# Loops written out and new orders of work in a two-layer attention and mixture-of-experts kernel

**Profile.** One profiled execution on the slowest core, in us unless ns is written; L12 is line 12 of the kernel. 1 busy time (PEld: TensorE's weight loads), 2 busy tenths in 40 slices (PEclk: granted clock), 3 DMA queues, 4 the chain that ended last, 5 costly groups with the idle time before them and its releaser, 6 DMA issues.

```text
span 1148.1 us, 21081 instructions
## 1 busy us (share of the span) xinstructions
PE 984.3 (86%) x5622; PEld 637.3 (56%) x5624; DVE 847.1 (74%) x1872; ACT 610.4 (53%) x1186; POOL 583.9 (51%) x631
## 2 busy tenths in 40 slices
PE   4689999999999999999999936888988999999920
PEld 3533343333434434388888826555557888888820
DVE  7577798889989898144544547688874989999846
ACT  5225688777887887733222317133325656556524
POOL 6247334433444430025455546388871666676754
PEclk9999899989999999999999965799998999999965
DMA  9774425334353531245566551122253777677535
GB/s 291 264 237 151 136 83 158 123 121 152 127 170 108 184 105 53 83 138 173 183 190 190 169 133 55 33 65 69 69 148 107 192 211 201 207 207 200 175 92 160
DMA packets 121871, 169.75 MB, mean 148 GB/s; under 512 B 18561, under 2 KB 82402, under 8 KB 118626
## 3 DMA queue, kind: packets, MB, share of 16 engines
q1 hardware_dynamic: 96706, 110.94, 33.9%
q0 software_dynamic: 16672, 54.08, 13.6%
q10 hardware_dynamic: 8448, 4.20, 1.4%
HBM read 106.71 MB, written 63.76 MB: 148 GB/s over the span
## 4 chain that ended last, share of the span: by engine, by line
PE 63%; issue 10%; DVE 9%; DMA 5%; ACT 5%; SPq 4%; POOL 3%; another core or an unknown queue 1%; DVEq 0%; ACTq 0%; POOLq 0%
PE ps L1103 11%; PE ps L1002 11%; PE ps L1148 8%; PE ps L321 5%; PE ps L323 5%; PE ps L322 4%; PE ps L1008 4%; DMA stage<-in_L_ffn_bo 3%; PE ps L1203 3%; POOL token_y L829 2%; ACT stage L1277 2%; PE ps L1046 2%; PE ps L1092 1%; DVE stage L1705 1%; PE ps L1121 1%
## 5 line engine op out<-in xcount | busy, mean ns | idle before, releaser
L1602 DVE TENSOR_REDUCE nmax<-ps 128x1 f32<-128x512 f32 x512 | 323.2, 681 | 37.4 <-PE ps L1008 32.9
L1277 ACT ACTIVATE stage<-ps 128x512 f32<-128x512 f32 x512 | 274.2, 594 | 71.8 <-PE ps L1002 62.5
L829 POOL DMA_INDIRECT token_y<-stage,ids_now x184 | 192.4, 1046 | 140.3 <-DVE stage L1657 57.1
L1008 PE MATMUL ps<-stage,stage 32*128 32x512 f32 x512 | 192.2, 528 | 15.0 <-DVE nmax L1602 8.0
L1002 PE MATMUL ps<-stage,stage 32*128 32x512 f32 x512 | 175.5, 502 | 15.4 <-ACT stage L1277 13.1
L1148 PE MATMUL ps<-stage,stage 128*128 128x128 f32 (+1 forms) x1288 | 171.7, 276 | 5.7 <-DVE stage L1717 4.9
L1148 PEld LDWEIGHTS ps<-stage,stage 128*128 128x128 f32 (+1 forms) x1288 | 164.5, 191 | 20.6 <-issue 7.1
L1002 PEld LDWEIGHTS ps<-stage,stage 32*128 32x128 f32 x512 | 71.3, 190 | 172.0 <-ACT stage L1277 138.7
L788 POOL DMA_INDIRECT slots_x<-xn,pos x128 | 132.6, 1036 | 53.7 <-issue 36.8
L1103 PE MATMUL ps<-stage,stage 128*32 128x512 f32 x1024 | 145.5, 642 | 0.0
L321 PE MATMUL ps<-stage,stage 128*128 128x512 f32 x322 | 140.8, 437 | 3.6 <-issue 3.6
(11 more groups left out here) (222 smaller groups left out, 1535.3 us busy)
## 6 DMA issues: line engine op xcount, KB each, us to landing
stage<-halves_w SPq DMA_DIRECT2D x23, 1024.0 KB
stage<-halves_w SPq DMA_DIRECT2D x23, 704.0 KB
stage<-slots_x SPq DMA_DIRECT2D x46, 260.0 KB
stage<-q_halves SPq DMA_DIRECT2D x32, 256.0 KB
halves_w<-stage POOLq DMA_DIRECT2D x16, 512.0 KB
k_halves<-stage SPq DMA_DIRECT2D x24, 256.0 KB
q_halves<-stage SPq DMA_DIRECT2D x24, 256.0 KB
stage<-k_halves SPq DMA_DIRECT2D x128, 48.0 KB
```

The costliest lines, as they stand in the source:

```text
L829: pool.indirect_dma_start(out=token_y, out_offset=bass.IndirectOffsetOnAxis(ap=ids_now[:, r, q:q + 1], axis=0), in_=ysb[:, r, q, :], in_of ...
L1008: pe.matmul(ps[:, (0, 1, 7)[bank_of(i)], :], head_rows(Qs, g2, j2)[:, t * P:(t + 1) * P], head_rows(Ks, g2, j2), start=True, stop=True).th ...
L1277: act.activation(probs[:, t % 2, j, :], ps[:, 2 + bank_of(i), :], ACT.Exp, scale=SCALE).then_inc(exp_set, 1)
L1602: dve.tensor_reduce(nmax[:, g % 2, at:at + 1], ps[:, (0, 1, 7)[bank_of(i)], :], AX, ALU.max, negate=True).then_inc(max_set, 1)
```

**Starting point.**

| | before |
|---|---|
| time, median of three | 1155.39 us |
| profiled execution: time, span | 1150.0 us, 1148.1 us |
| mean granted TensorE clock | 0.937 |
| PE busy | 984.3 us, 86% |
| DVE busy | 847.1 us, 74% |
| ACT busy | 610.4 us, 53% |
| POOL busy | 583.9 us, 51% |
| DMA traffic | 169.75 MB, 148 GB/s |
| chain that ended last | PE 63%, issue 10%, DVE 9%, DMA 5% |

**Reference program.**

```python
xn = _layernorm(x)
s = softmax_attention(xn, w_qkv, b_qkv, w_proj, b_proj)            # 16 heads of 8
scores = softmax(xn @ router_w); wts, idx = top_k(scores, 2)
y = (gelu(xn @ w1[e]) * (xn @ v1[e])) @ w2[e]                      # F = 352
x = x + s * silu(sum(wts * y[idx]) + bias)

xn = _layernorm(x)
KV = einsum('blhd,blhe->blhde', K, V)                              # Q, K, V = xn @ Wq.T, Wk.T, Wv.T
Y = einsum('blhd,blhde->blhe', Q, cumsum(KV, axis=1))              # then Y by Lm @ Lm.T, then Wc.T
probs = softmax(xn @ Wr + br); topw, topi = top_k(probs, 2); topw = topw / topw.sum()
h = gelu(xn @ Wi[e] + bi[e]) * sigmoid(xn @ Wg[e] + bg[e])         # F = 512
y = layernorm(xn + (h @ Wo[e] + bo[e])) * gamma[e] + beta[e]
x = x + s * silu(sum(topw * y[topi]))
```

**Modification.** Every loop becomes straight code. The token choices of layer 0 are cut into pieces that stand between VectorE's maxima of unit -2, and the totals and positions move to unit -1. The first loads are reordered and made smaller. In the chunk stage two steps change places, one outer product goes to VectorE and others move ahead. The weights of the second mixture are applied by ScalarE before its rows are scattered instead of in its combine. Fewer units hold `keep_busy` matmuls. The diff is cut to its core.

```diff
@@ softmax attention, chunk stage, mixtures: the loops
-            with eng.Fori(0, SEQS // 2 - 1) as b:
-                for s in range(1, 9):
-                    step(b * 8 + s, s % GROUPS, b * 2 + s // GROUPS, Now(s + 8))
-            for u in range(25, 33):
+            for u in range(1, 33):
                 step(u, u % GROUPS, u // GROUPS, Now(u))
...
-            for m in range(0, 4):
-                step(m, m, 0, lambda n, m=m: 0 <= m + n < TOK_TILES)
-            with eng.Fori(0, TOK_TILES // 8 - 1) as k:
-                for s in range(4, 12):
-                    step(k * 8 + s, s, k, lambda n: True)
-            for m in range(28, TOK_TILES + 3):
+            for m in range(first, TOK_TILES + 3):
                 step(m, m, 0, lambda n, m=m: 0 <= m + n < TOK_TILES)
...
-                with pe.Fori(1, TILES // 2) as k:
+                for k in range(1, TILES // 2):
...
@@ first loads
+        X_PARTS = ((0, 2), (2, 4), (4, SEQS))
-            for n in range(2):
-                sp.dma_start(xres[:, 16 * n:16 * n + 16, :],
-                             x[4 * n:4 * n + 4, :, :].rearrange("s (t p) d -> p (s t) d", p=P)).then_inc(ld_x[n], 16)
+            for n, (b0, b1) in enumerate(X_PARTS):
+                sp.dma_start(xres[:, QT * b0:QT * b1, :],
+                             x[b0:b1, :, :].rearrange("s (t p) d -> p (s t) d", p=P)).then_inc(ld_x[n], 16)
...
-            sp.dma_start(br_bc[:, :], br.partition_broadcast(P)).then_inc(ld_a, 16)
...
+            sp.dma_start(br_bc[:, :], br.partition_broadcast(P)).then_inc(ld_b, 16)
@@ load_group, attend
                 if not (isinstance(u, int) and u < 1):
                     sp.wait_ge(st_mm, u * 16)
+                elif u >= -1:
+                    sp.wait_ge(s_mm, u * 16 + 17)
...
+                    if isinstance(u, int) and u == 0 and t == 0:
+                        pe.wait_ge(vaug_set, 1)
+                        for _ in range(14):
+                            keep_busy(u)
...
-                if isinstance(u, int):
+                if isinstance(u, int) and (u < 1 or u > 28):
                     pe.matmul(ps[:, 6, :], wq_hi[:, 0, :], xT_hi[:, 0, :], start=True, stop=True)
...
+            def choices_between(t, j):
+                if (t, j) == (0, 0):
+                    sums(0)
+                if (t, j) == (0, 3):
+                    first_candidates(0)
+                    choice(0)
+                if (t, j) == (1, 1):
+                    first_out(0)
+                if (t, j) == (1, 3):
+                    second_candidates()
+                if (t, j) == (2, 2):
+                    choice(1)
+                if (t, j) == (3, 1):
+                    choice_weights(0)
@@ scatter of layer 1 and its outer products
-                    for m in (0, 1, 2):
+                    for m in range(4):
                         outer(m)
...
-                        if L == 1 and t % 4 == 2 and m < TOK_TILES:
+                        if L == 1 and t % 4 == 2 and m < TOK_TILES - 2:
                             outer(m)
@@ chunk on VectorE
+                if isinstance(m, int) and m == 28:
+                    dve.wait_ge(kv_even_set, 15)
+                    dve.wait_ge(qkv_set, m + 3)
+                    dve.wait_ge(sum_mm, m - 1)
+                    outer_product(dve, s + 2).then_inc(kv_even_set, 1)
@@ second mixture on ScalarE, combine on VectorE
+                def weighted(i, r, part):
+                    act.wait_ge(y_set[1], i + 1)
+                    for q in part:
+                        act.activation(ysb[:, r, q, :], ysb[:, r, q, :], copy_f, scale=wnow[:, r, q:q + 1]
+                                       ).then_inc(rows_weighted, 1)
...
-                    for q in range(QT):
-                        ins = dve.scalar_tensor_tensor(zg[:, r, q, :], yg[:, b % 4, 1, q, :],
-                                                       wsel[:, b * QT + q, 1:2], zg[:, r, q, :], ALU.mult, ALU.add)
-                    ins.then_inc(z_ready[L], 1)
+                    dve.tensor_tensor(zg[:, r, :, :], yg[:, b % 4, 0, :, :], yg[:, b % 4, 1, :, :], ALU.add
+                                      ).then_inc(z_ready[L], 1)
+
+                def product(b):
+                    r = b % 2
+                    dve.wait_ge(silu_set[L], b + 1)
+                    ins = dve.tensor_tensor(sg[:, r, :, :], sg[:, r, :, :], rows_of(attn, b), ALU.mult)
...
+            act.activation(rden[:, 0, 0:1], half[:, 0:1], ACT.Silu)
```

More of the change, by code:

```diff
@@ L189, in build @@
         NZ = TILES * TILE // P
+        SLOT_PARTS = [(a, min(a + 12, NZ)) for a in range(0, NZ, 12)]
+        N_SLOT = 16 * len(SLOT_PARTS)
         LOADS_AT, LOADS = 12 * SEQ, 8 * F1 + 14 * D + 8 * DX
@@ L244, in build @@
         stages[-1].close()
-        ld_x = [sem(f"ld_x{n}") for n in range(2)]
+        ld_x = [sem(f"ld_x{n}") for n in range(3)]
         ld_a = sem("ld_a")
@@ L273, in build @@
         h_set, down_mm, y_read = two("h_set"), two("down_mm"), two("y_read")
-        xb_set, y_set = sem("xb_set"), two("y_set")
+        xb_set, y_set = sem("xb_set"), (None, sem("y_set1"))
         est_chain, evar_set, erstd_set, xhat_set = (
@@ L474, in attend @@
             def attend(u, g, b, now):
+                if now.load:
+                    load_group(u, g, b if g == 0 else b + 1)
+                if now.low:
+                    max_rows(u + 1, (g + 1) % 2, (g + 1) % GROUPS)
                 if now.halves:
                     store_halves(b + 2)
[L477 to L480, removed]
             store_halves(0)
@@ L572, in expert_loads @@
                 refill(1, 1)
-                with sp.Fori(1, TILES // 2 - 1) as k:
+                for k in range(1, TILES // 2 - 1):
                     refill(k * 2, 0)
@@ L609, in load_chunk @@
                                      seq_of(src, b)[:, c * P:(c + 1) * P].bitcast(F32)).then_inc(xs_in[s % 4], 16)
+                if m == 6:
+                    expert_loads(1, first=True)
             sp.wait_ge(xlo_set[1], 2)
@@ L841, in experts @@
                         rows(i - 1, 1 - i % 2)
-                    with pool.Fori(2, TILES // 2) as k:
+                    for k in range(2, TILES // 2):
                         for r in range(2):
                             rows(k * 2 + r - 1, 1 - r)
-                    for i in range(TILES - 2, TILES):
-                        rows(i, i % 2)
+                    rows_of_tile(TILES - 2, 1)
+                    scatter(TILES - 2, 1, range(2))
+                    rows_of_tile(TILES - 1, 0)
+                    scatter(TILES - 2, 1, range(2, 4))
+                    scatter(TILES - 1, 0)
                     return
@@ L869, in experts @@
                 scatter(TILES - 2, 1, range(2))
+                rows_of_tile(TILES - 1, 0)
                 root(TILES - 1, 0)
                 scatter(TILES - 2, 1, range(2, 4))
-                rows_of_tile(TILES - 1, 0)
-                scatter(TILES - 1, 0)
+                for q in range(4):
+                    scatter(TILES - 1, 0, (q,))
             for b in range(SEQS):
                 token_root(0, b)
-                if b == 3:
-                    empty_slots()
+                if b + 1 < len(SLOT_PARTS):
+                    clear(b + 1)
             diagonal_weights()
-            pool.memset(vaug, 0.0).then_inc(vaug_const, 1)
-            pool.wait_ge(vaug_const, 1)
+            empty_slots()
             pool.memset(vaug[:, :, :, :, HD:HD + 1], 1.0).then_inc(vaug_const, 1)
@@ L892, in _ @@
             experts(1)
-            for b in range(SEQS):
-                gated(1, b)
         @block.tensor
@@ L941, in norm @@
                 for b in range(SEQS):
-                    if L == 0 and b == 4:
+                    if L == 0 and b == 2:
                         columns()
-                    if L == 0 and b == 6:
-                        pe.wait_ge(setup_ev, 1)
+                    if L == 0 and b == 3:
+                        pe.wait_ge(setup_ev, 2)
                         project(1, 0, 7)
@@ L962, in norm @@
                 if L == 1:
-                    chunk_head(chunk, -1)
-                    for _ in range(24):
+                    chunk_head(chunk, -1, 1)
+                    for _ in range(14):
                         pe.matmul(ps[:, 3, :], wq_hi[:, 0, :], xT_hi[:, 0, :], start=True, stop=True)
@@ L1028, in attend @@
                             pe.wait_ge(attn_set, b + 1)
-                        if isinstance(u, int) and u >= 2:
+                        if isinstance(u, int) and u >= 25:
                             pe.wait_ge(onorm_set, u - 1)
@@ L1047, in attend @@
                         mm.then_inc(oT_mm, 1)
-                    if t >= 2 and isinstance(u, int) and now.tail and g != 0:
+                    if t >= 2 and isinstance(u, int) and u >= 25 and now.tail and g != 0:
                         pe.wait_ge(onorm_set, u)
@@ L1193, in chunk @@
```

(89 more changed lines are left out.)

201 lines of the change are left out of this document (95 added, 106 removed).

**After the run.** Run time went down by 4.8%.

The changed kernel takes 1099.22 us (median of ten runs, 1096.66 to 1111.46) against 1157.37 us for the kernel before on the same chip: a ratio of 0.952, 95% interval 0.948 to 0.956. The ratios here leave slow runs out, so they are not always those of the medians. The profiled execution has a span of 1103.6 us, 44.5 us less than before.

What follows compares the result with a forecast made beforehand. The prediction took TensorE to bound the attention and second mixture, with waits elsewhere; 8 + 6 + 5 + 5 + 5 + 11 + 7 = 47 us against 1155.39 gave 1108 us, range 1078 to 1138.

Steps and rivals of the forecast that it cites:

- The way to a slower time: Straight code fetched once per instruction, fetches queueing behind data on busy DMA engines: some 1175 us; slower by over 2% 0.05.
- the start: Before the attention: smaller first loads give 5 us, token choices spread among VectorE's maxima give back another 5 us.
- the joint of the layers: Between the layers: candidates taken before the exponentials and the earlier table load give 5 us.
- the chunk stage: GpSimd's scatters end it; one outer product to VectorE, another moved ahead, three jumps of 1.9 us gone: 11 us.
- the attention: TensorE-bound stretch, busy 95.5 of 100 us: removing three jumps and dropping filler matmuls gives 8 us.
- the mixtures: Both mixtures: some ten jumps in each, mostly hidden behind queued matmuls; straight code gives 6 us together.
- the tail: Last 48 us without matmuls: weights taken before the scatter shorten the combine, loads still bound it: 7 us.

Runs made afterwards that it cites:

- second profile of the new kernel: The new kernel unchanged, run and profiled again beside later experiments as their base: 1098.5 us, 0.959 of the kernel before.

**Why the prediction was right, and where its terms were not.**

The prediction named 1108 us from a sum of 47 us; the kernel takes 1099.2, and the direction, the size and the range held. The way to a slower time, fetches that stall the straight code, did not come. That the total fits is in part luck, as the terms were off both ways: the start, the joint of the layers and the chunk stage were put at 26 us together and gave some 3 to 5, while the attention, the mixtures and the tail were put at 21 us and gave 41 to 45 in the profiles. The profiles account for 44.5 us in all, 48 with the second profile of the new kernel; the medians differ by 58 us beside the kernel before of 1157.4 us and by 49 beside the one of 1147.8 us.

**The main cause** is the straight code: with every loop put back and all new orders kept, the kernel took 1122.4 us, against 1098.5 for the straight one. That is 24 us of a gain of 49, where the kernel before takes 1147 to 1148 us (the two ran on two chips; by their ratios to the kernel before it is 22 us). By the traces it is 19 us, of which 1.8 are a tile at half clock rather than jumps. The second cause is the weighting of the second mixture's rows before their scatter, with the product on VectorE: with the old combine alone put back the kernel took 1113.5 us, 15 us more, and the trace shows 11.5 us more between the last scatter and the end.

**Both mixtures, 6 us forecast, some 14 by the loops.** This step failed in size: the prediction took a TensorE that is 97.1 of 100 us busy for nearly full, and the jumps for hidden behind queued matmuls. They were not hidden: without jumps TensorE starts 632 matmuls in the same 100 us of the first mixture, with them 601, at a busy share of 100 and 97%. The jumps cost 7.6 us in the first mixture (9.4 with a slow first tile at half clock, which is not theirs) and 6.8 in the second, 3.3 by the other profile of the new kernel. Against the kernel before, the second mixture keeps 1.1 us of it in one profile of the new kernel and 4.6 in the other. The first of these has 3.5 us of TensorE's waits for loads of the output bias where the other has 0.7; what took the rest stays open.

**Attention, 8 us forecast, 20.5 measured.** Three jumps are 2.5 us of it, as the loops put back show, 0.8 us each where the prediction took 1.9; the old order inside the units (32 of them, each a sequence and four heads) costs 0.7 us in each of six. Most of the rest lies in the first four units, 60.1 us before and 46.8 after (52.3 in the second profile of the new kernel, where a piece at half clock falls into them): the eight output matmuls of a step take 1.86 us until 103 us before, and 1.00 us from 85 us on after. In the new kernel the same eight take 1.86 to 1.94 us between 152 and 163 us, where its trace shows a granted clock of 0.50. So in the kernel before TensorE ran the first 22 us of the attention at half clock (1.2 GHz), which now run at full; one of the four units also held a piece of 10 us at half clock. The prediction did not see this at all: the page before shows full clock for that stretch, and only the durations tell. Neither the 14 filler matmuls nor the place of the token choices explains it alone, since the new kernel without fillers has the 0.99 us at 85 us, and with the token choices in one piece its attention lasts as long. No run took both away, and which order brings the clock up there stays open.

**Start, 10 us forecast, nothing measured.** The mechanism came: the chain's first load lands at 5.2 us, not 15.35, and the first maximum starts at 37 us instead of 50. It was given back to two things that the change itself brought: ScalarE waits 14.0 us, until 53.9 us, for slots whose store is now issued at 32.2 us instead of 15.6, and 14 filler matmuls take 4.9 us. The first exponential starts at 82.2 us, 82.4 before. Without the fillers it started at 77.7 us; the wait for the slots is read from the chain, and no run took it away. With the token choices back in one piece it starts at 82.1 us, so the 5 us for them were worth nothing.

**Joint of the layers, 5 us forecast, 1.5 measured.** The combine gave 2.5 us, the routing lost 1.0. The candidates for each token's experts are indeed taken before the exponentials, but two of VectorE's steps run into outer products that GpSimd now makes at that time. The chain of VectorE in the new kernel, and GpSimd in order of time:

```profile
691.90 2.07 DVE pick L1556
693.99 0.43 DVE kmax L1567
694.44 1.61 DVE hot L1568
```

```profile
691.53 4.23 POOL L374 TENSOR_TENSOR stage<-stage 128x1024 f32<-128x1024 f32 x2 [3.42 <-ACT stage L1387]
```

L1568 takes 1.61 us here and 0.42 us for the second choice, when no outer product runs; each of the two slow steps ends within 0.3 us of an outer product. The Trainium skill's "SBUF — State Buffer", section "Who interferes with whom", says that a VectorE instruction with two SBUF inputs contends with a GpSimd instruction that reads SBUF; the lines above agree, and no run took the outer products away.

**Chunk stage, 11 us forecast, 1 to 3 measured.** The prediction said that GpSimd's scatters end the stage and still counted three jumps of 1.9 us of other engines. From first to last scatter it takes 119.4 us before, 118.2 after and 118.2 with the loops put back: a jump that is not on GpSimd is worth nothing there. All profiles with the new order have 116.1 to 118.5 us, so the outer products taken off GpSimd shortened it by 3.3 us at most. GpSimd's scatters grew meanwhile, from 1056 to 1150 ns each in the first two profiles; why is not shown.

**Tail, 7 us forecast, 11.9 measured.** The mechanism was right, that the additions become shorter until the loads bound the tail: it is 26.5 us long instead of 38.4, and its loads keep the DMA engines busy for 0.95 of it, at 247 GB/s. The bound by the loads is lower than guessed.

**What to carry to other kernels.**

A TensorE that looks 97% busy can still lose 5% to jumps: count the matmuls of a stretch, or take the busy time of the weight loads, before calling it full. Look at which engine ends a stage before giving a removed jump a price: jumps cost 7.6 us in a mixture bound by TensorE and nothing in a stage bound by scatters. When work moves to an earlier place, ask what then stands in front of the next step, and what its new neighbours share with it: 13 us of an earlier start were lost again behind a wait for a store and filler matmuls.

**What the runs showed of the hardware.**

The profile of the kernel before shows full clock for its first 100 us, while eight output matmuls take 1.86 us at 94 us and 1.00 at 107 us. In the new kernel the same eight take 1.86 us at 152 us, where its trace shows a granted clock of 0.50; so TensorE ran at half before, too. Durations of one and the same matmul are the safer reading at the start of a trace. Pieces of 10 to 14 us at half clock fall into the attention in some profiles and not in others: a unit of 13.1 us lasted 18.6 or 18.7 in both profiles of the new kernel, in a different unit each time, and none did in the profile without the fillers.
